# A two-layer graph network: a half of a loop body gets a sixth tile of 70 edges, fetched row by row by SyncE and ScalarE

## The edit

The edges are split anew: a half holds five whole tiles and a lone tile of 70 edges in one column, 2630 edges in all. That gives 38 bodies of twelve tiles (456 tiles and a tail of 120 edges in one column). The rows of a lone tile are not gathered by GpSimd: SyncE fetches 36 and ScalarE 34 of them, each by a DMA of its own whose address comes from a register that was loaded from the index list. In layer 0 ScalarE does this in batches of eight to ten between the steps of tiles; in layer 1 in one go. One-hot, message and sums of a lone tile work on one column of four; the edge network works on the whole tile.

Around this, the node constants move from SyncE's queue to ScalarE's, the first four blocks of x come in a load of their own, and the clearing of the accumulator and the target spans of the tiles move behind the node loop.

```diff
...
+    WHOLE = 5
+    GROUP = WHOLE + 1
     BODY = 2 * GROUP
...
+    LONE_SP, LONE_ACT = 36, 34
+    LONE = LONE_SP + LONE_ACT
+    HALF_E = WHOLE * ST + LONE
+    BODIES = E // (2 * HALF_E)
...
+        SP_BATCHES = (24, LONE_SP - 24)
+        ACT_BATCHES = (8, 8, 8, LONE_ACT - 24)
+
+        def fetch_row(engine, l, h, r, reg, landed):
+            engine.dma_start(
+                rows[r : r + 1, h * GROUP + WHOLE, 0, :],
+                (node_table, node_table2)[l][bass.ds(engine.snap(reg, min_val=0, max_val=N - 1), 1), :],
+            ).then_inc(landed, 16)
...
+            def fetch_rows(l, h, i):
+                sp.wait_ge(lone_ix_loaded[l][h], i * 16 + 16)
+                sp.sem_inc(lone_begun[0], 1)
+                at = 0
+                for n in SP_BATCHES:
+                    sp.reg_load(lone_regs[0:n], lone_ix[0:1, h, at : at + n])
+                    for k in range(n):
+                        fetch_row(sp, l, h, at + k, lone_regs[k], lone_by_sp[l][h])
+                    at += n
...
             def layer_loads(l):
+                ready, count = ((table_ready, 16 * NODE_STORES), (table2_ready, 16 * CHUNKS))[l]
+                sp.wait_ge(ready, count)
+                for h in range(2):
+                    fetch_rows(l, h, 0)
                 sp.reg_mov(done, 0)
                 with sp.Fori(0, BODIES - 1) as i:
                     for h in range(2):
 
+                        sp.wait_ge(lone_ix_read[l][h], i + 1)
+                        sp.sem_inc(lone_begun[0], 1)
+                        load_lone_ix(l, h, i * 2 + (2 + h))
                         sp.wait_ge(msg_ready[l], i * BODY + (h + 1) * GROUP)
+                        sp.sem_inc(lone_begun[0], 1)
                         load_group(l, h, i * 2 + (2 + h))
-                    next_chunk(sp, done, limit, i + 1, lambda c: store_chunk(l, c))
+                        fetch_rows(l, h, i + 1)
+                        if h == 0:
+                            next_chunk(sp, done, limit, i, lambda c: store_chunk(l, c))
...
-            nc.gpsimd.memset(acc[0:F, 0, 0:ZERO_CUT], 0.0).then_inc(s_pool, 1)
...
                 with pool.Fori(1, BODIES) as i:
-                    for u in range(BODY):
+                    for u in whole_u:
                         gather(l, i, u, i * BODY + (u + 1 - BODY))
...
         def _(act):
+            act.wait_ge(s_zero, 4)
+            for o, a in NODE_CONSTS:
+                act.dma_start(o, a).then_inc(s_node_const, 16)
...
+            def begin_rows(l, h, i, used):
+                act.wait_ge(lone_ix_loaded[l][h], i * 16 + 16)
+                if used is not None:
+                    act.wait_ge(msg_ready[l], used)
+                act.sem_inc(lone_begun[1], 1)
+
+            def fetch_rows(l, h, batch):
+                at, n = LONE_SP + sum(ACT_BATCHES[0:batch]), ACT_BATCHES[batch]
+                act.reg_load(lone_regs[0:n], lone_ix[0:1, h, at : at + n])
+                for k in range(n):
+                    fetch_row(act, l, h, at + k, lone_regs[k], lone_by_act[l][h])
+                if batch == len(ACT_BATCHES) - 1:
+                    act.sem_inc(lone_ix_read[l][h], 1)
...
+            ROWS_AT = {3: (1, 0), 8: (0, 1)}
+
+            def row_step(i, u, last=False):
+                for first, (h, ahead) in ROWS_AT.items():
+                    if first <= u < first + len(ACT_BATCHES) and not (last and ahead):
+                        if u == first:
+                            begin_rows(0, h, i + ahead, i * BODY + first)
+                        fetch_rows(0, h, u - first)
...
                     step(i, u, None)
                     if u == NORM_AFTER:
                         next_chunk(act, rooted, limit, i, roots0)
+                    row_step(i, u)
...
             with act.Fori(0, BODIES - 1) as i:
+                all_rows(1, i, i * BODY + 1)
+                all_rows(0, i + 1, i * BODY + GROUP)
                 next_chunk(act, copied, limit, i + 1, lambda c: finish1(c, i * BODY + BODY))
...
+            def rows_landed(l, i, u):
+                if isinstance(i, int) and i * BODY + u == FULL:
+                    dve.wait_ge(gathered[l][0], BODIES * ALL_GATHERS + 16)
+                elif whole(u):
+                    dve.wait_ge(gathered[l][slot_of(u)], uses(i, u) * ALL_GATHERS)
+                else:
+                    h = half_of(u)
+                    dve.wait_ge(lone_by_sp[l][h], uses(i, u) * 16 * LONE_SP)
+                    dve.wait_ge(lone_by_act[l][h], uses(i, u) * 16 * LONE_ACT)
...
```

More of the change, by code:

```diff
@@ L66, in bass_gnn_resnorm_d2_kernel @@
     ST = P * J
[L67 to L70, removed]
+    WHOLE = 5
+    GROUP = WHOLE + 1
     BODY = 2 * GROUP
-    BODIES = FULL // BODY
-    assert FULL == BODY * BODIES
+    LONE_SP, LONE_ACT = 36, 34
+    LONE = LONE_SP + LONE_ACT
+    HALF_E = WHOLE * ST + LONE
+    BODIES = E // (2 * HALF_E)
+    HALVES = 2 * BODIES
+    HALVES_E = HALVES * HALF_E
+    FULL = BODY * BODIES
+    TAIL_P = E - HALVES_E
+    assert LONE <= P and 0 < TAIL_P <= P and HALVES <= P
     TILES = FULL + 1
@@ L77, in bass_gnn_resnorm_d2_kernel, with by_half, whole_tiles, lone_tile @@
     assert CH * CHUNKS == NB and CH * F <= 512
-    RC = FULL // P
-    R_REST = FULL - RC * P
     node_table = nc.dram_tensor("node_table", (NB * P, F), f32, kind="Internal").ap()
     node_table2 = nc.dram_tensor("node_table2", (NB * P, F), f32, kind="Internal").ap()
-    def grouped(a):
-        return a[0 : FULL * ST].rearrange("(g s p j) -> g p s j", s=GROUP, p=P, j=J)
+    def by_half(a):
+        return a[0:HALVES_E].rearrange("(g e) -> g e", e=HALF_E)
+    def whole_tiles(a):
+        return by_half(a)[:, 0 : WHOLE * ST].rearrange("g (s p j) -> g p s j", p=P, j=J)
+    def lone_tile(a):
+        return by_half(a)[:, WHOLE * ST :].rearrange("g (p o) -> g p o", o=1)
+    def lone_row(a):
+        return by_half(a)[:, WHOLE * ST :]
     def rest(a):
-        return a[FULL * ST : E].rearrange("(p j) -> p j", j=J)
+        return a[HALVES_E:E].rearrange("(p o) -> p o", o=1)
     weight_flat = edge_weight.rearrange("e o -> (e o)")
-    attr_groups = edge_attr[0 : FULL * ST, :].rearrange("(g s p j) k -> g p s (j k)", s=GROUP, p=P, j=J)
-    attr_rest = edge_attr[FULL * ST : E, :].rearrange("(p j) k -> p (j k)", j=J)
+    attr_halves = edge_attr[0:HALVES_E, :].rearrange("(g e) k -> g e k", e=HALF_E)
+    attr_whole = attr_halves[:, 0 : WHOLE * ST, :].rearrange("g (s p j) k -> g p s (j k)", p=P, j=J)
+    attr_lone = attr_halves[:, WHOLE * ST :, :]
     ctx = ExitStack()
@@ L128, in bass_gnn_resnorm_d2_kernel @@
         assert at_w + 2 * CH * F <= NB * F
-        dst_rows = work_i[:, 0 : RC * ST].rearrange("p (c e) -> p c e", c=RC)
-        dst_rows_r = work_i[0:R_REST, RC * ST : (RC + 1) * ST]
-        dst_rows_t = work_i[0:1, (RC + 1) * ST : (RC + 1) * ST + TAIL_P * J]
+        dst_list = acc[:, 1, 0 : HALF_E + TAIL_P].bitcast(i32)
+        dst_rows = dst_list[0:HALVES, 0:HALF_E]
+        dst_rows_t = dst_list[0:1, HALF_E : HALF_E + TAIL_P]
         rows = sb("rows", [P, BODY, J, F])
@@ L178, in bass_gnn_resnorm_d2_kernel @@
         wcomp_r = sb("wcomp_r", [P, R, B])
-        RCH = RC + 2
+        lone_ix = sb("lone_ix", [1, 2, LONE + 2], i32)
+        RCH = GROUP + 1
         spans_i = sb("spans_i", [P, RCH, 2], i32)
@@ L218, in bass_gnn_resnorm_d2_kernel @@
         s_edge_const = sem("s_edge_const")
+        s_x_first = sem("s_x_first")
         s_x = sem("s_x")
@@ L248, in bass_gnn_resnorm_d2_kernel @@
         gathered = [[sem(f"gathered{l}_{u}") for u in range(BODY)] for l in range(2)]
+        lone_ix_loaded = [[sem(f"lone_ix_loaded{l}{h}") for h in range(2)] for l in range(2)]
+        lone_ix_read = [[sem(f"lone_ix_read{l}{h}") for h in range(2)] for l in range(2)]
+        lone_by_sp = [[sem(f"lone_by_sp{l}{h}") for h in range(2)] for l in range(2)]
+        lone_by_act = [[sem(f"lone_by_act{l}{h}") for h in range(2)] for l in range(2)]
+        s_lone = sem("s_lone")
+        lone_begun = [sem(f"lone_begun_{name}") for name in ("sp", "act")]
         transposed = sem("transposed")
@@ L289, in uses, with loads, whole, columns @@
             return i + (u // BODY) + 1
+        def loads(i, u):
+            return BODIES * 32 + 16 if isinstance(i, int) and i * BODY + u == FULL else uses(i, u) * 32
+        def whole(u):
+            return u % GROUP < WHOLE
+        def columns(u):
+            return J if whole(u) else 1
+        SP_BATCHES = (24, LONE_SP - 24)
[5 more added lines that the diff above has]
+            ).then_inc(landed, 16)
         def next_chunk(engine, done, limit, k, work_on):
@@ L338, in bass_gnn_resnorm_d2_kernel @@
         NORM_AFTER = 2
+        FIRST = 4
         CUT = 28
@@ L346, in _ @@
             x_main = x[0 : (NB - 1) * P, :].rearrange("(b p) f -> p b f", p=P)
-            sp.dma_start(x_sb[:, 0:CUT, :], x_main[:, 0:CUT, :]).then_inc(s_x, 16)
+            sp.dma_start(x_sb[:, 0:FIRST, :], x_main[:, 0:FIRST, :]).then_inc(s_x_first, 16)
```

(163 more changed lines are left out.)

39 lines of the change are left out of this document (14 added, 25 removed).

## What the kernel has to compute

```python
# layer 0
x_t = mlp2(x, W1n, b1n, W2n, b2n)             # leaky ReLU inside
e_t = mlp2(edge_attr, W1e, b1e, W2e, b2e)
agg = segment_sum(x_t[src] * e_t * dp_scale, dst, 12500)
y = layernorm(x + agg * res_w) * gamma + beta
x = layernorm(x + y)
# layer 1
xw = einsum('ni,rio->rno', x, einsum('rb,bio->rio', w_comp, weight))
h = relu(segment_sum(xw[etype, src] * norm, dst, 12500) + h_bias)
out = layernorm(x + h)
```

## Where the time went without the edit

| | |
|---|---|
| median of 3 runs | 6280.89 us (6277.71 to 6290.27) |
| the profiled execution | 6257.11 us, span 6255.2 us |
| TensorE / weight loads | 43% / 37% busy |
| VectorE | 33% busy |
| ScalarE | 8% busy |
| GpSimd | 48% busy, 2958.8 us of it in 3128 gathers of 946 ns |
| DMA engines | 147.38 MB, mean 24 GB/s |
| chain that ended last | another core or an unknown queue 43%, PE 18%, issue 16%, DVE 13% |

### Profiler output for the unedited kernel

One profiled execution on the slowest core, in us unless ns is written; L12 is line 12 of the kernel. 1 busy time (PEld: TensorE's weight loads), 2 busy tenths in 40 slices (PEclk: granted clock), 3 DMA queues, 4 the chain that ended last, 5 costly groups with the idle time before them and its releaser, 6 DMA issues.

```text
span 6255.2 us, 58843 instructions
## 1 busy us (share of the span) xinstructions
PE 2676.2 (43%) x14343; PEld 2314.8 (37%) x14344; DVE 2057.0 (33%) x3777; ACT 514.1 (8%) x1241; POOL 2980.4 (48%) x3191
## 2 busy tenths in 40 slices
PE   5444444444443443444443443444434444444444
PEld 4333333333333333333333433434333343443344
DVE  4222222222222222223233333343333334433334
ACT  2111111111111111111110000000000000000000
POOL 4554454444444444443435554445454444444443
PEclk8666666766666666666666666666666666666666
DMA  3111111111111111111111111111111111111111
GB/s 66 27 27 26 28 27 24 28 25 26 26 25 24 26 27 27 25 26 23 22 23 19 19 19 18 18 20 19 20 19 20 19 19 19 20 20 20 20 20 17
DMA packets 506007, 147.38 MB, mean 24 GB/s; under 512 B 403200, under 2 KB 455668, under 8 KB 505978
## 3 DMA queue, kind: packets, MB, share of 16 engines
q0 software_dynamic: 100096, 102.60, 8.7%
q1 hardware_dynamic: 405882, 44.44, 5.1%
HBM read 137.18 MB, written 9.62 MB: 23 GB/s over the span
## 4 chain that ended last, share of the span: by engine, by line
another core or an unknown queue 43%; PE 18%; issue 16%; DVE 13%; DVEq 7%; ACT 2%; ACTq 0%; DMA 0%; SPq 0%; POOL 0%; POOLq 0%
PE ps_agg L1099 7%; DVE work L964 4%; DVEq L731 3%; PE ps_agg L1093 3%; PE ps_o L1084 3%; DVE work L764 2%; PE ps_z L1072 2%; DVEq L773 1%; DVE hid L813 1%; PE ps_fin L1182 1%; PE ps_o L1080 1%; DVE work L946 1%; DVEq L778 1%; ACT L552 1%
## 5 line engine op out<-in xcount | busy, mean ns | idle before, releaser
L498 POOL DMA_INDIRECT rows<-node_table,src_ix x3128 | 2958.8, 946 | 3193.6 <-issue 1766.9
L1099 PE MATMUL ps_agg<-work 128*128 128x128 f32 x6256 | 1153.3, 364 | 1599.8 <-DVE work L964 1130.0
L1099 PEld LDWEIGHTS ps_agg<-work 128*128 128x128 f32 x6256 | 1090.5, 273 | 1661.7 <-DVE work L964 1180.5
L778 DVE TENSOR_TENSOR acc<-acc,ps_agg 64x128 f32 (+1 forms) x782 | 272.6, 349 | 2533.8 <-remote 1754.4
L1080 PE MATMUL ps_o<-b2e,ones 3*128 3x256 bf16 x391 | 131.9, 337 | 1524.1 <-DVE hid L813 1302.5
L764 DVE TENSOR_TENSOR work<-ps_x,rel 128x512 f32<-128x512 f32 x782 | 540.8, 692 | 420.8 <-DVE acc L778 240.0
L1080 PEld LDWEIGHTS ps_o<-b2e,ones 3*128 3x128 bf16 x391 | 37.1, 95 | 1631.6 <-DVE hid L813 1373.0
L1093 PE MATMUL ps_agg<-work 128*64 128x128 f32 x3128 | 560.2, 337 | 16.2 <-issue 15.7
L1093 PEld LDWEIGHTS ps_agg<-work 128*64 128x64 f32 x3128 | 444.9, 172 | 108.7 <-issue 107.5
L964 DVE TENSOR_TENSOR work<-rows,ps_z 128x1024 f32<-128x1024 f32 x391 | 473.1, 1210 | 8.6 <-DMA rows<-node_table,src_ix 8.6
L813 DVE SCALAR_TENSOR_TENSOR hid<-ps_z,b1e_c,low 128x256 f32<-128x256 f32 x391 | 187.7, 480 | 670.2 <-ACT low L552 457.4
(11 more groups left out here) (105 smaller groups left out, 1201.6 us busy)
## 6 DMA issues: line engine op xcount, KB each, us to landing
rows<-node_table,src_ix POOLq DMA_INDIRECT x3128
attr<-in_edge_attr_dram SPq DMA_DIRECT2D x78, 320.0 KB
node_table<-x_sb SPq DMA_DIRECT2D x14, 224.0 KB, 2.4
node_table<-work SPq DMA_DIRECT2D x24, 128.0 KB, 2.0
out_dram<-x_sb SPq DMA_DIRECT2D x13, 224.0 KB
src_ix<-in_src_dram SPq DMA_DIRECT2D x156, 10.0 KB, 2.0
dst_ix<-in_dst_dram SPq DMA_DIRECT2D x156, 10.0 KB, 2.2
attr<-in_edge_type_dram SPq DMA_DIRECT2D x78, 10.0 KB
```

Source lines behind the costliest of these rows:

```text
L498: nc.gpsimd.indirect_dma_start(rows[0:n, slot_of(u), j, :], None, table, bass.IndirectOffsetOnAxis(ap=src_ix[0:n, half_of(u), col : col + ...
L778: return nc.vector.tensor_tensor(a, a, sums, ALU.add)
L1099: last = nc.tensor.matmul(bank[:, pr * P : (pr + 1) * P], scaled[:, ring, j, 2 * pr : 2 * pr + 2, :].rearrange("p b f -> p (b f)"), hot[:, ...
```

## On the chip

The changed kernel takes 7537.5 us (median of 8 runs, 7532.27 to 7548.74), the kernel before 6281.65 us beside it: 1.2 times as long, 95% interval 1.1987 to 1.2013. That is 1,256 us more, where 269 us more was forecast; the time lies outside the range.

What follows compares the result with a forecast made beforehand. The prediction took a loop of two non-overlapping parts, GpSimd's gathers and the consumers' last tiles, as the bound. Its sum was 6281 - 158 - 10 + 441 = 6554, given as 6550 us, range 6120 to 7000.

Steps and rivals of the forecast that it cites:

- The sign: Whole kernel: slower, at chance 0.65, against 0.30 for faster and 0.05 for within 0.2%.
- The loop that bounds the kernel: In each half, GpSimd's 25 us of gathers and the consumers' last tiles do not overlap; about 39.4 us a half.
- Two halves fewer a layer: Both layers: 76 halves in place of 78, with the same 20 gathers in each, remove 158 us.
- The row fetches: SyncE's and ScalarE's queues: 0.43 us a row, 15 us each a half, not expected free but left out of the sum.
- The sixth tile: Before each half's index load: one more tile, 3.5 us in the first layer, 2.3 in the second, adds 441 us.
- The start: Ahead of the node loop: the 5.37 us clearing and a little more go, about 10 us gained together.
- The other side: Rival: lone tile passes while consumers stand during GpSimd's issuing, half stays near 39.4 us, total about 6120 us; faster 0.30.

## Afterwards

### Why the prediction was wrong

The sign was right; the size was not. The main cause of the loss is the issuing of the 70 rows of a half by SyncE and ScalarE, which is slow while GpSimd gathers. With both engines' row fetches left out the kernel took 6654.7 us, 1.0644 times the kernel before; with them 1.2 times. So 843 of about 1,250 us are theirs, if the changed kernel is taken at 1.2 times the kernel before that ran beside this one.

The times by layer, from the first gather to the first gather of layer 1 and from there to the end of the span, in the profiled executions:

| kernel | layer 0, us | layer 1, us | time, us |
|---|---|---|---|
| before | 3,180 | 2,995 | 6,281.65 (6,248.16 beside the experiments) |
| the change | 3,968 | 3,505 | 7,537.5 |
| the change without row fetches | 3,322 | 3,249 | 6,654.7 |
| rows by SyncE alone | 3,444 | 3,429 | 6,955.77 |
| rows by ScalarE alone | 3,892 | 3,252 | 7,228.51 |

- **The loop that bounds the kernel: right.** The prediction read that GpSimd is not the bound by itself: it gathers for 25 us, the consumers stall meanwhile, finish the half, and only then are the next indices loaded. The change kept that order and made its second part longer; GpSimd's wait for indices went from 1,378 to 2,013 us, and all its idle time before gathers from 3,194 to 4,558 us.
- **Two halves fewer a layer, 158 us gained: right as a term, but far too small to matter.**
- **The row fetches: the step that failed.** The prediction saw that SyncE's rows stand ahead of the next index load and ScalarE's between the steps of the edge network, and said that they would not be free. It priced a row at 0.43 us of issuing, 15 us of each engine a half, and yet put nothing for it into the sum: the term left out measured 843 us. The price was too low as well, for it came from the start of the kernel, where nothing gathers. A row does cost 0.4 us once the gathers are over, but 3.5 to 4.2 us in the middle of those of the half that was read, and 1.04 us on the average of SyncE's 36. With a quarter of the gathers the 36 rows took 19.5 us in place of 37.4 us.
- **Where each engine's rows cost.** In layer 1 it is SyncE: 36 rows last 37 us, so that the index load comes 3.6 us after the last message of the half, and the half takes 3,505 / 76 = 46.1 us, without rows 42.75. With SyncE's rows alone layer 1 keeps 180 of 256 us, with ScalarE's alone 3. ScalarE's rows beside SyncE's add another 76 us (3,505 against 3,429): by the traces SyncE's 36 rows last 37.1 us beside them and 36.1 us without (means of the 76 halves), 1 us a half. In layer 0 it is ScalarE: a batch of ten that falls into the gathers lasts 21.5 us, and VectorE waits 26 us for the activation behind it; such waits grow from 457 to 1,528 us in the run, and are 184 us without rows. With ScalarE's rows alone layer 0 keeps 570 of 646 us, with SyncE's alone 122.
- **The sixth tile: put too low, and wrong in its parts.** It was put at 3.5 us in layer 0 and 2.3 us in layer 1, 5.8 together. Without rows a half takes 43.7 us (3,322 / 76) against 40.8 before (3,180 / 78), and 42.75 against 38.4: 2.9 and 4.35 us, 7.25 together, in which all that the change adds to a half besides the rows is contained. In layer 1 the narrow work is short, but it begins only after the sums of the tile before, 3.85 us from one scaling to the next in the half that was read. So the loss without rows is 407 us where 273 were forecast. The kernel without rows also moves 380 packets of instructions against 17 before; what part of the 407 us comes from them was not tried.
- **The start: 10 us forecast as gained, 3 us lost.** The clearing left the front of the node loop, but the node constants, now on ScalarE's queue, were used at 18.45 us in place of 10.37 us, and the first gather came at 82.31 us in place of 79.54 us. No run had one of these moves without the other.
- **The other side** was a sixth tile that passes while the consumers stand anyway. It does not: in the halves that were read three tiles get through by the time the consumers stall, as before, and the lone one comes after the gathers with the two others.

Contention in the DMA engines is not the main cause: layer 1 with ScalarE's 34 rows a half takes 3,252 us, without any rows 3,249. Nor is SyncE's code too long to stay loaded: with its rows alone the run moves 387 packets of instructions, without any rows 380. For ScalarE that stays open in part: with its rows alone the run moves 567 packets (575 in the change itself), and the added ones fall into layer 0, where its rows cost most. In the trace ScalarE there stands 2.8 us after the branch that ends a body, in 37 bodies, 84 us of the 570; without its rows a pause there of over 1 us comes once. What more the loading of code costs it was not tried. The Trainium skill, page "Advanced Engine Details and Errata", section ISA Cache, gives an engine other than TensorE 32 KB of instructions in two lines; that bodies of twelve tiles begin to reload agrees with 17 against 380 packets, though no run here shows the size.

### What to carry to other kernels

Price a DMA that is to be issued inside a loop from a stretch in which the loop's other work runs, not from the quiet start of the kernel: here a row took eight to ten times as long in the middle of a burst of gathers, and 2.4 times (1.04 against 0.43 us) on the average of a half. A queue that issues many small DMAs is an engine with a busy time of its own, which the busy shares do not show; whatever stands behind them in that queue, an index load or an activation, pays for it. Moving work off an engine that waits for its indices helps only if the indices come sooner.

### What the runs showed of the hardware that was not expected

- In the middle of a burst of indirect gathers SyncE issues a 256-byte row only every 3.5 to 4.2 us, afterwards every 0.4 us. It is not the DMA alone that is slow. A row is three instructions: two for registers and the DMA, with medians of 44, 29 and 228 ns over the run. From 5529 to 5542 us in layer 1 of the changed kernel nearly every one takes about 0.7 us, the register instructions too, and there is time between them that no instruction fills (count, duration ns min/median/max, first and last start us):

```profile
L329 SPq FUSED_REGOPS  x3: 689/700/700, 5531.0 to 5538.7; - x3
L327 SPq DMA_DIRECT2D rows<-node_table x4: 690/704/712, 5529.6 to 5540.8; - x4
L327 SPq MOVE rows<-node_table x3: 6/698/699, 5532.4 to 5540.1; - x3
```

  In the trace the slow ones begin 3.5 us after a burst's first gather and end 3.5 us after its last (medians of 147 bursts). Why the gathers do this was not settled. The Trainium skill, page "DMA: Bandwidth & Descriptors", section "Issuing engines are not separate DMA queues", calls the sequencer's time to start a DMA "usually small relative to the DMA itself". In the gathers it is not: 36 rows of 256 bytes held SyncE for 37.4 us, and a row took 3.5 to 4.2 us to issue where an index load of 10 KB has landed 2.0 us after its issue (median).
- VectorE stands too: in the kernel before it was idle for 17 us with its inputs ready, until 1.8 us after the last gather. Its waits before additions whose end the profile does not explain are 1,754 us in the kernel before, 1,331 us in the change and 40 us with a quarter of the gathers.
- The two engines' costs add up only in the total: 301 us for SyncE's rows alone, 574 us for ScalarE's, 843 us for both. By layers they do not: in layer 0 122 and 570 us against 646 for both, in layer 1 180 and 3 against 256.
